# Four-layer graph network on one core: the last step of layer 2 and the last two steps of layer 3 reordered by slots and halves

**Profiler page.** How to read it: one execution, slowest core, us unless ns; L and a number is a source line. 1 busy time by engine, 2 the same in 40 slices (tenths; PEclk the granted TensorE clock), 3 DMA queues, 4 the chain that set the end, 5 groups by cost and what they waited for, 6 DMA issues and landing times.

```text
span 601.4 us, 11286 instructions
## 1 busy us (share of the span) xinstructions
PE 539.0 (90%) x3508; PEld 474.7 (79%) x3508; DVE 429.6 (71%) x1446; ACT 368.4 (61%) x733; POOL 218.3 (36%) x253
## 2 busy tenths in 40 slices
PE   2999799489999879999999999999999999999461
PEld 2888544368787779998998999999999999889361
DVE  5588668678886166358878688787687685756895
ACT  1567692657755415536587686785785776775460
POOL 6750340366575250503516216226126026021231
PEclk9999899789999769999999999999999999999787
DMA  6232100221200000000000100100100100001002
GB/s 188 76 99 70 37 0 0 70 71 36 70 0 1 1 1 1 1 1 1 1 1 2 36 0 1 35 0 0 35 0 0 36 0 10 25 1 37 1 2 70
DMA packets 28382, 15.25 MB, mean 25 GB/s; under 512 B 2320, under 2 KB 28048, under 8 KB 28352
## 3 DMA queue, kind: packets, MB, share of 16 engines
q1 hardware_dynamic: 27792, 13.65, 7.9%
q0 software_dynamic: 560, 1.25, 0.6%
HBM read 10.69 MB, written 4.19 MB: 25 GB/s over the span
## 4 chain that ended last, share of the span: by engine, by line
PE 78%; DVE 13%; ACT 4%; issue 2%; POOL 2%; DMA 1%; DVEq 0%; SPq 0%; ACTq 0%; POOLq 0%
PE psum L237 14%; PE psum L239 14%; PE psum L238 14%; PE psum L1507 9%; PE psum L1332 5%; PE psum L1374 4%; PE psum L1449 2%; PE psum L1459 2%; PE psum L1381 2%; PE psum L1385 2%; PE psum L1395 2%; PE psum L1535 2%; DVE ln_st L183 2%; PE psum L1553 2%; DVE soft L865 2%
## 5 line engine op out<-in xcount | busy, mean ns | idle before, releaser
L202 POOL TENSOR_TENSOR ln_r<-ln_v,mhalf 128x8 f32<-128x8 f32 x32 | 53.3, 1665 | 233.1 <-DVE ln_v L196 233.1
L1507 PE MATMUL psum<-l2w_s,h 128*128 128x128 f32 x512 | 59.7, 275 | 0.0
L1507 PEld LDWEIGHTS psum<-l2w_s,h 128*128 128x128 f32 x512 | 59.0, 192 | 0.7
L237 PE MATMUL psum<-qt_hi,l2w_s_hi 128*128 128x512 f32 x128 | 52.7, 412 | 0.0
L239 PE MATMUL psum<-qt_hi,l2w_s_lo 128*128 128x512 f32 x128 | 50.5, 395 | 0.0
L238 PE MATMUL psum<-qt_lo,l2w_s_hi 128*128 128x512 f32 x128 | 50.4, 394 | 0.0
L231 ACT ACTIVATE keep_x<-keep_x,ln_b,ln_r (+1 forms) x112 | 46.0, 486 | 2.7 <-POOL ln_b L205 2.7
L1175 ACT ACTIVATE h<-psum 128x512 f32<-128x512 f32 x64 | 37.3, 593 | 15.1 <-PE psum L239 15.1
L183 DVE BATCH_NORM_STATS2 ln_st<-keep_x 128x6 f32<-128x128 f32 (+1 forms) x192 | 39.3, 277 | 2.8 <-ACT keep_x L1102 1.7
L237 PE MATMUL psum<-wgt_hi,h_hi 128*128 128x256 f32 x128 | 37.4, 292 | 0.9 <-DVE h_lo L842 0.9
L865 DVE SCALAR_TENSOR_TENSOR soft<-keep_x,wa 128x128 f32<-128x128 f32 x128 | 38.0, 362 | 0.0
(11 more groups left out here) (225 smaller groups left out, 1766.0 us busy)
## 6 DMA issues: line engine op xcount, KB each, us to landing
xin<-in_x SPq DMA_DIRECT2D x64, 128.0 KB, 2.2
out_x<-ob SPq DMA_DIRECT2D x32, 128.0 KB, 1.8
l2w_raw<-in_l2w POOLq DMA_DIRECT2D x1, 512.0 KB, 6.5
adjs<-in_adj SPq DMA_DIRECT2D x1, 256.0 KB, 2.8
adjs<-in_adj_t SPq DMA_DIRECT2D x1, 256.0 KB, 2.9
l2w_s<-in_l2w POOLq DMA_DIRECT2D x1, 256.0 KB, 6.2
w_raw<-in_w_t SPq DMA_DIRECT2D x1, 128.0 KB, 3.2
w2t<-in_w_t SPq DMA_DIRECT2D x1, 128.0 KB, 3.0
```

What stands on the lines that cost most here:

```text
L202: pool.tensor_tensor(ln.r[:].rearrange("p s k -> p (s k)"), ln.v[:].rearrange("p s k -> p (s k)"), mhalf[:], ALU.pow).then_inc(ln.root, 1)
L237: pe.matmul(o, lhs[0], rhs[0], start=start, stop=False)
L1507: i = pe.matmul(bank(s)[:, 0, k * D:(k + 1) * D], h2[:, s, g, j * N + t * P:j * N + (t + 1) * P], l2w3_s[:, g, :], start=(g == 0), stop=(g ...
```

**Starting point.**

- median of 3 runs: 604.58 us (604.26 to 605.24)
- profiled execution, its own time: 603.32 us
- its span in the profile: 601.4 us
- PE / DVE / ACT / POOL busy: 539.0 / 429.6 / 368.4 / 218.3 us
- share of the chain that ended last: PE 78%, DVE 13%, ACT 4%, issue 2%, POOL 2%, DMA 1%

**Task.**

```python
def reference(x, adj, ...):
    x = _layernorm(x + L0(x, adj))   # A_hat @ x, @W1.T, batchnorm, relu, @W2.T, batchnorm
    x = _layernorm(x + L1(x, adj))   # edge attention: gather, leaky relu, segment softmax, scatter
    x = _layernorm(x + L2(x, adj))   # adj*adj mixes x@W1, relu, @W2, relu, @W3
    x = _layernorm(x + L3(x, adj))   # dense graph attention
    return x

def L0(features, A):
    A_norm = A + eye(n)
    deg = sum(A_norm, axis=0) + sum(A_norm, axis=1) - diagonal(A_norm)
    A_hat = A_norm * rsqrt(deg)[:, None] * rsqrt(deg)[None, :]
    h = relu(batchnorm((A_hat @ features) @ W1.T + b1))
    return batchnorm(h @ W2.T + b2)

def L3(h, adj):
    Wh = h @ W
    e = leaky_relu((Wh @ a1)[:, :, None] + (Wh @ a2)[:, None, :], 0.2)
    e = where(adj == 0, -inf, e)
    return softmax(e) @ Wh
```

**Change tried.**

`K`, `M` and `L` are steps 5, 6 and 7. Step L is written out with an order of its own: the scores and exponentials of step M and the first slot of step L's layer norm, scores and maxima are put between its products. Behind it, layer 3 of M and L goes slot by slot and, for turning, attending and adding, by halves (`j`, one batch item). These products are single fp32 ones, with no low parts; `h2` takes the turned exponentials, and the sums and norms are done in place in `xn`, each slot or half with banks of its own. The last norms have a power of GpSimd for each slot or half. At the start the degrees come from row sums on VectorE, and TensorE only spreads their inverse roots. At the second batch norm the statistics read PSUM ahead of the copy, GpSimd takes the root, and the table load of ScalarE is put ahead of it. The first product of pass 2 waits for one of the two row blocks instead of both.

```diff
--- before.py
+++ after.py
@@ -380,12 +384,27 @@
                     sp.wait_ge(ln0.added, 2 * p + s - 1)
                     load_x(s, 2 * p + s, x_in2)
-            with sp.Fori(0, IT) as p:
+            with sp.Fori(0, IT - 2) as p:
                 for s in range(2):
                     sp.wait_ge(ln3.done, 2 * p + s + 1)
                     for t in range(T):
                         sp.dma_start(out_nat[:, t, bass.ds(4 * p + 2 * s, 2), :], ob[:, s, t, :, :]).then_inc(stored[s], 16)
+            def store_half(p, s, j):
+                q = 2 * p + s
+                sp.dma_start(out_nat[:, :, 2 * q + j, :], xn[:, q, :, j, :]).then_inc(stored[s], 16)
+            for j in range(2):
+                sp.wait_ge(ln1.done, 2 * IT + j + 1)
+                store_half(IT - 1, 0, j)
+            for s in range(2):
+                sp.wait_ge(ln3.done, 2 * (IT - 2) + s + 1)
+                for j in range(2):
+                    store_half(IT - 2, s, j)
+            for j in range(2):
+                sp.wait_ge(ln1.done, 2 * IT + 2 + j + 1)
+                store_half(IT - 1, 1, j)
             for s in range(2):
                 sp.wait_ge(stored[s], 32 * IT)
@@ -473,6 +492,9 @@
             link(pool.tensor_scalar(same[:], diff[:], 0.0, None, ALU.is_equal))
             pool.tensor_scalar(reset[:], same[:], 1.0, BIG, ALU.subtract, ALU.mult)
+            pool.wait_ge(bn_eps, 1)
+            pool.tensor_tensor(bco[:, 1, 2:3], bagg[:, 2:3, 1], mhalf[:, 0:1], ALU.pow).then_inc(bn_root, 1)
...
-            step(IT - 1, two_ahead=False, ahead=False)
-            ln_power(pool, IT - 1, ln2)
-            split_x3(IT - 1, False)
+            def end_power(s):
+                pool.wait_ge(ln0.var, IT + s + 1)
+                pool.tensor_tensor(ln0.r[:, s], ln0.v[:, s], mhalf[:, 0:4], ALU.pow).then_inc(ln0.rstd, 1)
+            def fin_power(s, j):
+                pool.wait_ge(ln1.var, IT + 2 * s + j + 1)
+                pool.tensor_tensor(ln1.r[:, s, j::2], ln1.v[:, s, j::2], mhalf[:, 0:2], ALU.pow).then_inc(ln1.rstd, 1)
+            ln_power(pool, IT - 2, ln2)
+            ln_power(pool, IT - 3, ln3)
+            end_power(0)
+            end_power(1)
             ln_power(pool, IT - 2, ln3)
-            ln_power(pool, IT - 1, ln3)
+            for s in range(2):
+                for j in range(2):
+                    fin_power(s, j)
...
@@ -594,36 +629,28 @@
             dve.wait_ge(pz, 4)
             dve.wait_ge(s_adj, 32)
-            dve.tensor_tensor(degm[:], adj_sb, adjt_sb, ALU.add)
             for t in range(T):
                 blk = slice(t * P, (t + 1) * P)
-                i = dve.tensor_tensor(prod[:, t, blk], adj_sb[:, t, blk], ident[:], ALU.mult)
+                dve.scalar_tensor_tensor(out=degm[:, t, :], in0=adj_sb[:, t, :], scalar=1.0, in1=adjt_sb[:, t, :],
+                                         op0=ALU.mult, op1=ALU.add, accum_out=degc[:, 0, t:t + 1])
+                i = dve.scalar_tensor_tensor(out=prod[:, t, blk], in0=adj_sb[:, t, blk], scalar=1.0, in1=ident[:],
+                                             op0=ALU.mult, op1=ALU.mult, accum_out=degc[:, 1, t:t + 1])
             link(i)
-            for t in range(T):
-                blk = slice(t * P, (t + 1) * P)
-                i = dve.tensor_tensor(degm[:, t, blk], degm[:, t, blk], prod[:, t, blk], ALU.subtract)
-            link(i)
-            for t in range(T):
-                blk = slice(t * P, (t + 1) * P)
-                i = dve.tensor_tensor(degm[:, t, blk], degm[:, t, blk], ident[:], ALU.add)
-            i.then_inc(deg_ready, 1)
-            link(dve.tensor_copy(at1[:], adjt_sb))
+            dve.tensor_tensor(degc[:, 2, :], degc[:, 0, :], degc[:, 1, :], ALU.subtract).then_inc(deg_ready, 1)
+            dve.wait_ge(at_ready, 1)
             for t in range(T):
                 blk = slice(t * P, (t + 1) * P)
                 i = dve.tensor_tensor(at1[:, t, blk], at1[:, t, blk], ident[:], ALU.add)
             link(i)
-            dve.wait_ge(s_small, 16 * SMALL)
-            link(dve.tensor_copy(w1t[0][:], w1_raw[:]))
-            dve.tensor_tensor(w1t[1][:], w1_raw[:], w1t[0][:], ALU.subtract)
             dve.wait_ge(deg_root, 1)
-            dve.reciprocal(dinv_bc[:], root_bc[:])
-            link(dve.reciprocal(dinv[:], root[:]))
+            dve.reciprocal(dinv[:], root[:]).then_inc(dinv_ready, 1)
+            dve.wait_ge(dinv_spread, 1)
             for t in range(T):
                 i = dve.scalar_tensor_tensor(out=at1[:, t, :], in0=at1[:, t, :], scalar=dinv[:, t:t + 1],
-                                             in1=dinv_bc[:], op0=ALU.mult, op1=ALU.mult)
+                                             in1=bank(0)[:, 0, 0:N], op0=ALU.mult, op1=ALU.mult)
             link(i)
...
@@ -647,6 +674,10 @@
                     i.then_inc(h_stat, 1)
             x0_low(0)
+            dve.wait_ge(s_small, 16 * SMALL)
+            link(dve.tensor_copy(w1t[0][:], w1_raw[:]))
+            dve.tensor_tensor(w1t[1][:], w1_raw[:], w1t[0][:], ALU.subtract)
             agg_low(0)
             dve.wait_ge(keys_compared, 1)
...
+                if turn == 2:
+                    dve.tensor_copy(oraw[:, Q - 1, :], bank(1)[:, 0, :]).then_inc(o_out, 1)
+                bn_link(dve.tensor_tensor(shift, bias, mean, ALU.subtract))
                 dve.wait_ge(bn_root, turn)
-                bn_link(dve.reciprocal(rstd, rstd))
-                dve.tensor_tensor(shift, bias, mean, ALU.subtract)
+                if turn == 1:
+                    bn_link(dve.reciprocal(rstd, rstd))
                 bn_link(dve.tensor_tensor(scale, rstd, gamma, ALU.mult))
                 bn_link(dve.tensor_tensor(shift, shift, scale, ALU.mult))
                 return dve.tensor_tensor(shift, shift, beta, ALU.add)
@@ -690,13 +726,23 @@
                          bnp[:, 0:2], bnp[:, 2:4], bnp[:, 4:6], 1).then_inc(bn1_ready, 1)
-            with dve.Fori(0, IT) as p:
-                for s in range(2):
-                    q = 2 * p + s
-                    dve.wait_ge(o_done, q + 1)
-                    dve.tensor_copy(oraw[:, q, :], bank(s)[:, 0, :]).then_inc(o_out, 1)
-                    wait_apart(dve, dc, o_out, q + 1)
-                    dve.bn_stats(bst2[:, q, :], oraw[:, q, :]).then_inc(o_stat, 1)
+            def o_stats(p, s):
+                q = 2 * p + s
+                dve.wait_ge(o_done, q + 1)
+                dve.bn_stats(bst2[:, q, :], bank(s)[:, 0, :]).then_inc(o_stat, 1)
+            def o_copy(p, s):
+                q = 2 * p + s
+                dve.tensor_copy(oraw[:, q, :], bank(s)[:, 0, :]).then_inc(o_out, 1)
+            with dve.Fori(0, IT - 1) as p:
+                for s in range(2):
+                    o_stats(p, s)
+                    o_copy(p, s)
+            o_stats(IT - 1, 0)
+            o_copy(IT - 1, 0)
+            o_stats(IT - 1, 1)
             dve.wait_ge(o_stat, Q)
             coefficients(slice(2, 3), [bst2[:].rearrange("p q c -> p (q c)")],
...
@@ -992,29 +1038,206 @@
             with dve.Fori(3, IT - 2) as p:
...
-            norm3(IT - 1)
+            L, M, K = IT - 1, IT - 2, IT - 3
+            def slot_scores(p, s, c, ok):
+                for k in range(4):
+                    to = soft[:, s, k, 0:D] if c else wv[:, s, k // 2, k % 2, :]
+                    i = dve.scalar_tensor_tensor(out=to, in0=xn[:, 2 * p + s, k // 2, k % 2, :], scalar=1.0,
+                                                 in1=wa[:, c, :], op0=ALU.mult, op1=ALU.mult, accum_out=s12[:, s, c, k:k + 1])
+                i.then_inc(ok, 1)
+            def end_norm_stats(s):
+                dve.wait_ge(ln2.added, 2 * L + s + 1)
+                for k in range(4):
+                    i = dve.bn_stats(ln0.st[:, s, k, :], xn[:, 2 * L + s, k // 2, k % 2, :])
+                i.then_inc(ln0.stats, 1)
+                dve.wait_ge(ln0.stats, 2 * IT + s + 1)
+                for k in range(4):
+                    i = dve.bn_aggr(ln0.ag[:, s, k, :], ln0.st[:, s, k, :])
+                i.then_inc(ln0.mean, 1)
+                dve.wait_ge(ln0.mean, IT + s + 1)
+                dve.tensor_scalar(ln0.v[:, s], ln0.ag[:, s, :, 1], LN_EPS, None, ALU.add).then_inc(ln0.var, 1)
+            def end_norm(s):
+                dve.wait_ge(ln0.rstd, IT + s + 1)
+                for k in range(4):
+                    y = xn[:, 2 * L + s, k // 2, k % 2, :]
+                    i = dve.tensor_scalar(y, y, ln0.ag[:, s, k, 0:1], ln0.r[:, s, k:k + 1], ALU.subtract, ALU.mult)
+                i.then_inc(ln0.done, 1)
+                dve.wait_ge(ln0.done, s + 1)
...
+            def end_maxima(s):
+                dve.wait_ge(s2_done, 2 * L + s + 1)
+                for k in L3_ORDER:
+                    dve.tensor_tensor_reduce(out=soft[:, s, k, :], in0=bank(s)[:, 0, (k % 2) * N:(k % 2 + 1) * N],
+                                             in1=mask[:, k // 2, :], scale=1.0, scalar=-2 * BIG, op0=ALU.add,
```

(347 more changed lines are left out.)

67 lines of the change are left out of this document (34 added, 33 removed).

**Forecast.** The prediction took pass 1 as bound by TensorE and the tail by VectorE and waits for it. Savings of 4.5 + 2 + 13.5 = 20 us gave 584.5 us, raised to 585.5 for small waits, range 579 to 592.

**Outcome.** Run time went down by 3.1%.

The changed kernel takes 586.18 us (584.76 to 587.13, 4 runs) against 604.82 us for the kernel before: a ratio of 0.9693, with an interval of 0.9675 to 0.971. That is 18.6 us less. The profiled execution took 586.41 us, its span is 584.6 us.

The account below looks back on a forecast made before the run.

Parts of the forecast that it names:

- 4.5 us at the start: Before pass 1: row sums on VectorE and reciprocals of two columns bring TensorE's first products sooner, 4.5 us less, kept through pass 1.
- 2 us at the second batch norm: At the second batch norm: the 0.70 us copy and 1.28 us table load leave the chain, 2 us less.
- 13.5 us in the end: Behind TensorE's dense work: fp32 products drop low parts, halves overlap, work moves under step 7; end at 588, 13.5 us sooner.
- small waits: Between halves in the new end: small waits raise the forecast from 584.5 to 585.5 us.
- First: Step 7: TensorE takes about 2.5 us more and may stall 2 us for VectorE; last layer 2 sum near 560 us.
- Second: Behind the last sum of layer 2: about 22 us of VectorE work, 4 us of waits, 2 us for the store.
- Third: Behind TensorE's dense work: the 45.5 us tail was taken as bound by VectorE and by waits for it.
- The way to the other side, 606 us: Step 7: slot 0's norm ahead of s3_low makes VectorE hold TensorE up, short waits return the rest; 606 us, slower 0.03.

**Why the prediction was right in its sum, and where one term was wrong.**

The prediction gave 585.5 us with a range of 579 to 592, as a sum of three parts: 4.5 us at the start, 2 us at the second batch norm, 13.5 us in the end. The kernel took 586.18 us, 18.6 us less than the 604.82 us of the kernel before. The main cause is the end: with the old end put back the kernel took 599.47 us, at a ratio of 0.99 to the kernel before, against 0.9693 with the new one, so the end is worth 12.5 us of the 18.6. Behind the last sum of layer 2 VectorE is busy for 24.1 us in place of 36.0 and idle for 5.2 us in place of 9.5. The other parts were worth 5.7 us (start) and 0.4 us (second batch norm). So the start gave 1.2 us more than forecast, the batch norm 1.6 us less and the end 1.0 us less, and 1 us had been added for small waits. That the total came within 0.7 us is in part luck: these errors cancel.

**The start, 4.5 us: right within its interval.** The forecast was that row sums on VectorE replace 3.6 us of degree sums on TensorE and a long reciprocal, and that pass 1 carries the gain through. TensorE's first product of pass 1 moved from 15.49 to 10.33 us, and the kernel with this part alone took 599.83 us against 605.49, or 5.7 us less (interval of the ratio 0.9885 to 0.993, which is 4.2 to 7.0 us). Not all of the gain is carried through, though: with this part alone the profiled execution had its first product 4.97 us sooner and the start of pass 2 4.23 us sooner, and pass 2, of which a larger part then ran at TensorE's lower clock, lasted 30.60 us in place of 29.98. A second table load of ScalarE, which the sum left out, held the root up by about 0.4 us. The reciprocal on the chain fell from 1.75 us for 256 columns to 0.18 us for two. The Trainium skill, page "VectorE: DVE Perf Modes", section "First, the fixed hardware budget", says that VectorE divides iteratively, with a repeat count of 8. The trace of the kernel before fits this: 1.75 us for a reciprocal over 256 columns is 6.8 ns for each, beside 0.9 ns in a copy of 512 columns that took 0.44 us. The repeat count itself is in no trace here.

**The second batch norm, 2 us: the term that failed.** The forecast was that VectorE's copy of the last slot out of PSUM, 0.70 us, and a table load of 1.28 us leave the chain, as the statistics now read PSUM ahead of the copy. The load did; the copy still stands in the chain, with 0.62 us, but beside GpSimd's power, which takes 0.58 us. From TensorE's last product to ScalarE's first output it became 3.95 us in place of 5.49. A product of one column, which takes 0.17 us elsewhere in this chain, lasted 1.12 us (102.50 to 103.61). It ended with GpSimd's product of 512 columns, which ran from 102.31 to 103.60 us. In the kernel before the same two ended within 0.02 us of each other, and VectorE's took 0.73 us. So some 1 us in the new chain is VectorE's operation lasting until GpSimd's is done; no run moved GpSimd's away.

What the sum left out is that the same edit changes pass 2 for all 16 slots: it lasted 29.98 us before, 30.60 us with the new beginning alone, and 32.08 us with this part added. Beside the new beginning the part is worth 0.4 us (599.47 against 599.83), which can't be told from nothing. The split wait is not the reason: with one wait for each slot restored, pass 2 still lasted 31.76 us. Nor is the clock, but for a small part. Reckoned at full clock, by the clock granted in it, pass 2 takes 27.6 to 27.8 us in all three traces in which VectorE copies each slot out of PSUM before its statistics, and 29.2 to 29.5 us in all five with the statistics first, some 1.6 us more. So of the 2.2 us between the kernel before and the changed one, the clock takes 0.6. What is left of the edit is that VectorE reads the statistics from PSUM ahead of the copy, so that a bank is given back later. The traces show TensorE waiting for it: its next weight load for the bank comes 0.24 us behind the end of the copy, where it came 0.7 us behind it before. A kernel with nothing changed but this order was not run.

**The end, 13.5 us: right in its form, 12.5 us measured.** The forecast had three steps. First, step 7 on TensorE gets about 4.5 us longer, and the last sum of layer 2 comes that much later in its own step. It got 4.3 us longer (44.51 against 40.21), 2.1 us of it a wait of TensorE for VectorE's scores of slot 0. Second, about 28 us follow where 45.5 did: 22 of VectorE's work, 4 of waits and 2 for the last store. It was 29.2: 24.05 of work, 2.8 of waits and 2.4 from VectorE's end to the end of the span. So the work was put 2 us too low and the waits 1.2 us too high. Third, VectorE bounds them. It was busy for 24.05 of the 26.85 us up to its last instruction, but the chain of waits also runs through ScalarE for 7.1 us there (558.52 to 565.58), so VectorE is not the only bound.

The runs also show which parts of the new end pay, about which the forecast was vague. Behind the last sum of layer 2 the profiled executions had:

| end | us behind the last sum | VectorE busy | VectorE idle |
|---|---|---|---|
| before | 45.5 | 36.0 | 9.5 |
| single fp32 products, old order | 42.5 | 30.3 | 12.2 |
| fp32, by slots, all behind the old step 7 | 37.8 | 31.7 | 6.1 |
| the changed kernel | 29.2 | 24.1 | 5.2 |

- The fp32 products took 3.9 us off the time (601.54 against 605.49 us on one chip). They free VectorE of 5.7 us, but 2.7 us of it come back as idle time: it waits 6.0 us for GpSimd's roots in place of 2.0.
- The order by slots, with sums in place, banks for each slot and smaller roots, which were not tried apart from it, gives 4.7 us more in these windows. VectorE's work does not shrink; its idle time halves. In the old order with fp32 products it waited 6.0 us in three pieces for GpSimd's roots, and in the order by slots 0.3 us. That one slot's work fills the other slot's waits is the reading that fits this.
- Putting slot 0 and step 6 under step 7's products takes another 8.6 us off the end and puts 4.3 us onto step 7. With this undone the kernel had a ratio of 0.9731 (0.9707 to 0.9756) against 0.9693 (0.9675 to 0.971). That is 2.3 us by the times, with intervals that overlap a little, and 4.3 us by the windows. Ahead of that run 5 to 8 us had been expected: the longer step was counted at its 4 us, but what moves was put too high.
- The halves of TensorE and ScalarE give nothing that can be measured. With their waits, and those of VectorE's sums, made waits for a whole slot, the ratio was 0.9684 (0.9661 to 0.9706). Sums and norms by halves were kept in that run, so of those nothing is shown.

**The way to the other side, 606 us.** It was that VectorE, given slot 0's norm ahead of the low parts which TensorE needs, holds TensorE up. TensorE's wait in the trace is another one, 2.1 us for VectorE's scores of slot 0, ahead of spreading them; for the low parts of that place no wait over 0.2 us is listed. The forecast had counted 2 us for such waits, and it was no more.

**What to carry to other kernels.**

When the end of a pipelined kernel is bound by VectorE, count VectorE's busy and idle time behind the last product apart: taking work off it can simply turn into waits, as 2.7 of 5.7 us did here, and in this kernel they went when the work was ordered so that a second, independent slot stood ready. Work that is moved under a stage bound by TensorE is not free, since half of what it saved behind the stage came back in it here. An edit inside a loop of 16 slots, made for what happens once behind it, has to be priced for all slots: 1.5 us gained behind pass 2 were spent in it, where by the traces two operations of VectorE, in place of one, then stood between TensorE and its bank.

**What the runs showed of the hardware.**

- A copy ahead of a square root on ScalarE brought a second table load of 1.28 us onto the chain of the start, from 4.82 to 6.10 us. VectorE had the degrees ready at 5.66 us, so it cost about 0.4 us. The Trainium skill, page "ScalarE: Activation LUTs", section "What ACT_TABLE_LOAD costs", gives about 1283 ns for the load, and the trace agrees with 1283 ns. It adds about 1.38 us of drain, which this case doesn't show: the root started at 6.12 us, right behind the load.
- GpSimd's power of small tiles goes by columns: 1.64 us for 8, 1.01 us for 4 and 0.70 us for 2. So the two roots by halves of a slot cost 1.40 us together where one for four columns costs 1.01, but the first result is there sooner.
- A product of one column on VectorE, otherwise 0.17 us, lasted 1.12 us beside a product of 128x512 on GpSimd, and the two ended within 0.01 us of each other (103.61 and 103.60 us). In the kernel before the same pair ended at 106.81 and 106.79 us, and VectorE's took 0.73 us.
- Equal code ran pass 2 in 32.16 us in one execution and in 31.05 us in another. From 68 to 80 us the granted clock was 0.77 in the first and 0.86 in the second. TensorE's clock had fallen to its lower level, 1.2 GHz, behind the pause between the passes (0.50 granted from 67.7 to 72 us in the first), and it stayed there longer in the first. A difference of 1 us between two profiled executions of these kernels is therefore no evidence by itself, unless the length is reckoned with the granted clock: that gives 29.3 and 29.5 us for the two.
